# First folds started unseeded, one load for weights 0 and 1, FFN rounding moved to VectorE, tail reordered: a LoRA-conditioned layer with an int8 FFN

### What does this kernel compute?

```python
out  = einsum('btc,oc->bto', x, W_base) + b_base
h    = einsum('btc,erc->bter', x, As)
y    = out + einsum('bter,eor,be->bto', h, Bs, cond) * 2.0
# int8 FFN on y, with the residual
ys   = max(abs(y), axis=tokens' rows) / 127 ; rs = max(abs(rhs), axis=0) / 127
acc  = int(round(y / ys)) @ int(round(rhs / rs))
return x + acc * ys * rs
```

### What does the change do?

At the start, the base weights come in two loads of 512 KB instead of three of 256, 256 and 512 KB; the first holds weights 0 and 1 and stands directly behind the LoRA load. Bank 0 is seeded by a ScalarE copy instead of a TensorE product with the identity. TensorE first makes the parts of folds 2 and 3 that need no base weights (they start their banks unseeded, and VectorE adds the base weights later, as before), then folds 0 and 1, then the rest of 2 and 3. In batch 0 the four roundings of the FFN weights are VectorE operations ahead of the row maxima of tile 1, no longer ScalarE activations, and some of ScalarE's operations around them change places. In the tail the second set of TensorE transposes stands ahead of tile 2's int8 product instead of behind it, tile 3 is multiplied, dequantized, added and stored whole instead of in two column halves, and VectorE dequantizes tiles 2 and 3 before it adds either residual.

```diff
-            def load_weights(i, lo, hi):
-                sp.dma_start(w_base[:, lo:hi], w_base_t[lo:hi].rearrange("k p o -> p k o")).then_inc(w_in[i], 16)
-
             sp.dma_start(lora_sb[:], lora).then_inc(lora_in, 16)
+            sp.dma_start(w_base[:, 0:2].rearrange("p k o -> p (k o)"), w_base_01).then_inc(w_in[0], 16)
             for i in range(2):
-                load_weights(i, i, i + 1)
                 load_first_tiles(i, i, i + 1)
-            load_weights(2, 2, KC)
+            sp.dma_start(w_base[:, 2:KC].rearrange("p k o -> p (k o)"), w_base_23).then_inc(w_in[1], 16)
             sp.dma_start(bias_all[:], bias).then_inc(bias_in, 16)
             load_first_tiles(2, 2, NT)
             for h in range(2):
...
-            sp.wait_ge(last_out_set, 1)
-            sp.dma_start(last_rows[:, 2], out_sb[:, 1, 2]).then_inc(last_stored[2], 16)
-            for h in range(2):
-                cols = slice(h * N // 2, (h + 1) * N // 2)
-                sp.wait_ge(last_out_set, h + 2)
-                sp.dma_start(last_rows[:, 3, cols], out_sb[:, 1, 3, cols]).then_inc(last_stored[3 + h], 16)
+            for t in range(2, NT):
+                sp.wait_ge(last_out_set, t - 1)
+                sp.dma_start(last_rows[:, t], out_sb[:, 1, t]).then_inc(last_stored[t], 16)
 
...
             def fold(f, s, k):
 
                 if isinstance(f, int) and f < 2 * KC:
-                    pe.wait_ge(first_w_seed_set, f - KC + 1)
+                    pe.wait_ge(first_w_seed_set, f - KC + 2)
                 else:
                     wait(pe, w_seed_set, f - 2 * KC + 2)
                 ps = w_ps[k % 2]
...
-            def first_fold_hi(k):
-                seeded = k == 1
-                nc.tensor.matmul(first_w_ps[k][:], a_chunk(a_hi, 0, k), b_hi[:], start=(k > 1), stop=False,
-                                 skip_group_check=seeded)
-                pe.wait_ge(b_lo_set, 1)
-                nc.tensor.matmul(first_w_ps[k][:], a_chunk(a_hi, 0, k), b_lo[:], start=False, stop=False,
-                                 skip_group_check=seeded)
-
-            def first_fold_lo(k):
-                seeded = k == 1
-                pe.wait_ge(a_lo_set, 1)
-                nc.tensor.matmul(first_w_ps[k][:], a_chunk(a_lo, 0, k), b_hi[:], start=False, stop=True,
-                                 skip_group_check=seeded).then_inc(folded, 1)
+            def first_fold(k, a, b, start=False, stop=False):
+                return nc.tensor.matmul(first_w_ps[k][:], a_chunk(a, 0, k), b[:], start=start, stop=stop,
+                                        skip_group_check=k < 2)
 
...
-            pe.wait_ge(ident_set, 1)
-            pe.wait_ge(w_in[0], 16)
-            nc.tensor.matmul(first_w_ps[0][:], ident[:], w_base[:, 0], start=True, stop=False)
             pe.wait_ge(a_hi_set, 1)
             pe.wait_ge(b_hi_set, 1)
-            first_fold_hi(0)
-            first_fold_lo(0)
-            pe.wait_ge(w_seed_set, 1)
-            first_fold_hi(1)
-            first_fold_lo(1)
             for k in range(2, KC):
-                first_fold_hi(k)
-                first_fold_lo(k)
+                first_fold(k, a_hi, b_hi, start=True)
+            pe.wait_ge(b_lo_set, 1)
+            for k in range(2, KC):
+                first_fold(k, a_hi, b_lo)
+            for k in range(2):
+                if k == 0:
+                    pe.wait_ge(first_w_seed_set, 1)
+                else:
+                    pe.wait_ge(w_seed_set, 1)
+                first_fold(k, a_hi, b_hi)
+                first_fold(k, a_hi, b_lo)
+                pe.wait_ge(a_lo_set, 1)
+                first_fold(k, a_lo, b_hi, stop=True).then_inc(folded, 1)
+            for k in range(2, KC):
+                first_fold(k, a_lo, b_hi, stop=True).then_inc(folded, 1)
             first_product_chunk(0, 0)
             first_product_chunk(0, 1)
             first_product_chunk(1, 0)
...
-            def last_int8_product(t, ps, cols=slice(0, N)):
+            def last_int8_product(t, ps):
                 for k in range(KO):
-                    mm = nc.tensor.matmul(ps[:, 0:cols.stop - cols.start], q_t[:, t, k], f_q[:, k, cols],
-                                          start=(k == 0), stop=(k == KO - 1))
+                    mm = nc.tensor.matmul(ps[:], q_t[:, t, k], f_q[:, k], start=(k == 0), stop=(k == KO - 1))
                 mm.then_inc(z_mm, 1)
 
             pe.wait_ge(q_t_in[1], 16 * B)
             last_int8_product(1, w_ps[0])
+            last_transposes(1, NT - 1)
             pe.wait_ge(last_q_t_set, 1)
             last_int8_product(2, w_ps[1])
-            last_transposes(1, NT - 1)
-
             pe.wait_ge(last_q_t_set, 2)
-            last_int8_product(3, y_ps[2], slice(0, N // 2))
-            last_int8_product(3, y_ps[0], slice(N // 2, N))
+            last_int8_product(3, y_ps[2])
 
...
             def first_seed_w(f, k):
 
-                act.wait_ge(w_lo_set, f - 3 if f < KC + 2 else f - 1)
-                act.wait_ge(w_in[min(k, 2)], 16)
+                if f < KC:
+                    act.wait_ge(warmed, 1)
+                else:
+                    act.wait_ge(w_lo_set, f - 3 if f < KC + 2 else f - 1)
+                act.wait_ge(w_in[k // 2], 16)
                 nc.scalar.copy(w_ps[k % 2][:], w_base[:, k]).then_inc(first_w_seed_set, 1)
 
...
-            def quantize_ffn_weights(h):
-                act.wait_ge(f_inv_set, 1)
-                for n in range(2 * h, 2 * h + 2):
-                    nc.scalar.activation(f_round[:, n], f_raw[:, n], ACT.Copy, bias=MAGIC + Q_OFF,
-                                         scale=f_inv[:, n:n + 1]).then_inc(f_round_set, 1)
-
...
             act.wait_ge(lora_in, 16)
             nc.scalar.copy(b_hi[:], b_raw).then_inc(b_hi_set, 1)
             gated_a_hi(0, 0)
+            first_seed_w(0, 0)
             first_tokens_hi(0)
             weights_hi(0, 0, 0)
+            weights_hi(1, 0, 1)
             first_tokens_hi(1)
-            weights_hi(1, 0, 1)
             gated_a_hi(1, 1)
             for k in range(2, KC):
                 weights_hi(k, 0, k)
                 first_seed_w(NT + 2, 2)
                 seed_y(3, 3)
...
+                first_seed_w(NT + 3, 3)
                 seed_y(NT, 0)
                 tokens_hi(0, 1, 0)
-                first_seed_w(NT + 3, 3)
-                quantize_ffn_weights(0)
                 weights_hi(NT + 2, 1, 2)
-                quantize_ffn_weights(1)
                 quantize(1, 1)
+                tokens_hi(0, 1, 1)
                 take_ffn_scales()
                 weights_hi(NT + 3, 1, 3)
                 integers(1, 1)
                 seed_y(NT + 1, 1)
-                tokens_hi(0, 1, 1)
                 take_ffn_weights()
                 quantize(2, 2)
...
-                dve.wait_ge(w_in[2], 16)
+                dve.wait_ge(w_in[k // 2], 16)
                 ps = w_bank(f, k)
...
+            def quantize_ffn_weights():
+                dve.wait_ge(f_inv_set, 1)
+                for n in range(NB):
+                    nc.vector.tensor_scalar(f_round[:, n], f_raw[:, n], f_inv[:, n:n + 1], MAGIC + Q_OFF,
+                                            ALU.mult, ALU.add).then_inc(f_round_set, 1)
+
...
-            dve.wait_ge(w_in[1], 16)
+            dve.wait_ge(w_in[0], 16)
             seed_w(1, 1)
             gate_a(1, 1)
             weights_lo(0, 0, 0)
...
+                quantize_ffn_weights()
                 rows(1, 1)
                 weights_lo(NT + 2, 1, 2)
...
-            def last_dequantize(to, ps, t, nth, cols=slice(0, N)):
+            def last_dequantize(to, ps, t):
                 n = NT + t
-                dve.wait_ge(z_mm, nth)
-                nc.vector.scalar_tensor_tensor(to, ps[:, 0:cols.stop - cols.start], y_scale[:, n:n + 1],
-                                               f_scale[:, cols], ALU.mult, ALU.mult).then_inc(z_set, 1)
+                dve.wait_ge(z_mm, TILES - NT + t + 1)
+                nc.vector.scalar_tensor_tensor(to, ps[:], y_scale[:, n:n + 1], f_scale[:],
+                                               ALU.mult, ALU.mult).then_inc(z_set, 1)
 
             dequantize(TILES - 4, 4)
             dve.wait_ge(out_set, TILES - 4)
-            last_dequantize(z[:, 1], w_ps[0], 1, TILES - 2)
+            last_dequantize(z[:, 1], w_ps[0], 1)
+            last_dequantize(z_last[:, 0], w_ps[1], 2)
+            last_dequantize(z_last[:, 1], y_ps[2], 3)
             dve.wait_ge(x_in[1], 16 * PAIRS)
             dve.wait_ge(stored[3], 16 * (PAIRS - 1))
-            last_dequantize(z_last[:, 0], w_ps[1], 2, TILES - 1)
             dve.wait_ge(z_set, TILES - 1)
             nc.vector.tensor_tensor(out_sb[:, 1, 2], z_last[:, 0], x_res[:, 1, 2], ALU.add).then_inc(last_out_set, 1)
-            for h in range(2):
-                cols = slice(h * N // 2, (h + 1) * N // 2)
-                last_dequantize(z_last[:, 1, cols], (y_ps[2], y_ps[0])[h], 3, TILES + h, cols)
-            for h in range(2):
```

(15 more changed lines are left out.)

### What does the profiler show before the change?

How to read it: one execution, slowest core, us unless ns; L and a number is a source line. 1 busy time by engine, 2 the same in 40 slices (tenths; PEclk the granted TensorE clock), 3 DMA queues, 4 the chain that set the end, 5 groups by cost and what they waited for, 6 DMA issues and landing times.

```text
span 289.8 us, 4556 instructions
## 1 busy us (share of the span) xinstructions
PE 282.1 (97%) x1258; PEld 206.5 (71%) x1258; DVE 206.1 (71%) x411; ACT 193.2 (67%) x346; POOL 180.7 (62%) x149
## 2 busy tenths in 40 slices
PE   7999999999999999999999999999999999999993
PEld 3786777777777777777777777777777777777761
DVE  3886679767687876867877676877767687665456
ACT  4789986667577576658657666766756766665430
POOL 1572586666857657775765866566585665666353
PEclk9999999999999999999999999999999999999998
DMA  7993254968968495766939567593865859345584
GB/s 232 412 425 92 53 166 129 277 193 256 209 209 252 122 306 169 244 191 205 285 109 305 183 206 220 166 324 112 266 223 183 237 150 321 126 127 191 156 298 156
DMA packets 44938, 61.48 MB, mean 212 GB/s; under 512 B 34944, under 2 KB 35200, under 8 KB 40960
## 3 DMA queue, kind: packets, MB, share of 16 engines
q1 hardware_dynamic: 44928, 61.36, 67.0%
HBM read 36.45 MB, written 16.78 MB: 184 GB/s over the span
## 4 chain that ended last, share of the span: by engine, by line
PE 95%; DMA 2%; DVE 1%; SPq 0%; issue 0%; DVEq 0%
PE y_ps L267 20%; PE y_ps L270 20%; PE y_ps L269 20%; PE z_ps L312 18%; PE w_ps L248 5%; PE w_ps L244 5%; PE w_ps L246 5%; DMA w_base<-w_base_t_dram 2%; PE w_ps L394 1%; DVE z_last L685 1%; DVE out_sb L695 0%; PE z_ps L324 0%; PE z_ps L331 0%; DVE w_ps L574 0%; PE w_ps L253 0%
## 5 line engine op out<-in xcount | busy, mean ns | idle before, releaser
L715 POOL TENSOR_TENSOR xt_lo<-xt,xt_hi 128x512 fp32r<-128x512 f32 x64 | 82.1, 1284 | 93.9 <-ACT xt_hi L434 85.8
L267 PE MATMUL y_ps<-w_hi,xt_hi 128*128 128x512 f32 x256 | 100.4, 392 | 0.0
L270 PE MATMUL y_ps<-w_hi,xt_lo 128*128 128x512 f32 x256 | 99.8, 390 | 0.0
L269 PE MATMUL y_ps<-w_lo,xt_hi 128*128 128x512 f32 x256 | 99.6, 389 | 0.0
L439 ACT ACTIVATE q<-y_ps,y_inv 128x512 f32<-128x512 f32 x64 | 44.1, 689 | 64.6 <-DVE y_inv L594 64.6
L724 POOL TENSOR_TENSOR out_sb<-z,x_res 128x512 f32<-128x512 f32 x62 | 80.2, 1295 | 8.1 <-DVE z L601 8.1
L588 DVE TENSOR_REDUCE y_max<-y_ps 128x1 f32<-128x512 f32 x64 | 44.2, 691 | 52.2 <-PE y_ps L270 51.4
L312 PE MATMUL z_ps<-f_q,q_t 128*128 128x512 bf16 x244 | 58.0, 380 | 0.0
L270 PEld LDWEIGHTS y_ps<-w_hi,xt_lo 128*128 128x128 f32 x256 | 48.1, 188 | 10.4
L269 PEld LDWEIGHTS y_ps<-w_lo,xt_hi 128*128 128x128 f32 x256 | 48.1, 188 | 10.2
L267 PEld LDWEIGHTS y_ps<-w_hi,xt_hi 128*128 128x128 f32 x256 | 48.1, 188 | 10.1
(11 more groups left out here) (70 smaller groups left out, 151.6 us busy)
## 6 DMA issues: line engine op xcount, KB each, us to landing
x_res<-x_in_dram SPq DMA_DIRECT2D x16, 1024.0 KB, 6.2
xt<-x_t_dram SPq DMA_DIRECT2D x15, 1024.0 KB, 5.2
out_dram<-out_sb SPq DMA_DIRECT2D x30, 512.0 KB, 3.2
f_raw<-ffn_w_dram SPq DMA_DIRECT2D x2, 512.0 KB, 8.0
q_t<-q_int SPq DMA_TRANSPOSE x62, 2.6
out_dram<-out_sb SPq DMA_DIRECT2D x3, 256.0 KB, 2.0
lora_sb<-lora_dram SPq DMA_DIRECT2D x1, 520.0 KB, 3.3
w_base<-w_base_t_dram SPq DMA_DIRECT2D x2, 256.0 KB, 4.2
```

What stands on the lines that cost most here:

```text
L267: nc.tensor.matmul(ps[:], hi, w_hi[:, s, k], start=(k == 0 and not seeded), stop=False, skip_group_check=seeded)
L269: nc.tensor.matmul(ps[:], hi, w_lo[:, s, k], start=False, stop=False, skip_group_check=seeded)
L270: return nc.tensor.matmul(ps[:], lo, w_hi[:, s, k], start=False, stop=(k == KC - 1), skip_group_check=seeded)
L715: nc.gpsimd.tensor_tensor(xt_lo[:, s, t], xt[:, s, t], xt_hi[:, s, t].bitcast(fp32), ALU.subtract).then_inc(xt_lo_set, 1)
```

### How long did it take before?

| quantity | value |
|---|---|
| time, median of 3 runs | 291.77 us (291.1 to 293.03) |
| the profiled execution's own time | 291.54 us |
| its span in the trace | 289.8 us |
| TensorE (PE) busy | 282.1 us, 97% of the span |
| TensorE weight load (PEld), VectorE (DVE), ScalarE (ACT), GpSimd (POOL) busy | 206.5, 206.1, 193.2, 180.7 us |
| share of the chain that ended last | PE 95%, DMA 2%, DVE 1% |
| mean granted TensorE clock | 0.997 of full speed |
| all waits of TensorE that the trace names | 1.1 us (first memset), 0.9 us (seed of bank 1), 0.7 us (before the FFN transposes), 0.7 us (before the last product) |

### What happened to the run time?

New time over old: 1.0048, so close to no change.

The new kernel takes 293.5 us (median of 19 executions, 291.66 to 294.04), against 291.53 us for the kernel before (19 executions, 291.1 to 293.03). Over all executions the ratio is 1.0048, 95% interval 1.0035 to 1.0061: slower by 0.35 to 0.6%. (The medians alone differ by 0.7%, because the new kernel's executions fall into two groups.) The forecast was 291.2 us in a range of 290.0 to 292.4.

The account below looks back on a forecast made before the run. The prediction took TensorE to bound the kernel, busy 282.1 of 289.8 us. The 0.3 us surviving from the start plus 0.2 from the tail took 0.5 us off 291.77: about 291.2 us, range 290.0 to 292.4.

Parts of the forecast that it names:

- The start: Before the first products: one load for weights 0 and 1 lets TensorE begin 1.5 us earlier; 0.8 us gained.
- The tail: Last product to final store: earlier transposes and whole residual adds clear of GpSimd; 0.2 us gained.
- The step that failed: Before the FFN transposes: VectorE roundings at 0.5 to 0.86 us each, scales copied at 24.35; 0.3 of 0.8 us survives.
- The prediction's own other side: Before the FFN transposes: roundings at 0.86 us each, copy at 25.95, transposes 0.9 us later; 292.4 us; no chance of its own.

Follow-up runs that it names:

- the middle part alone: Kernel before with only batch 0 changed: roundings on VectorE ahead of tile 1's maxima, ScalarE's new order; old start and tail; 293.94 us, ratio 1.0061.
- the second set: The kernel before, unchanged, timed for another 19 executions beside the experiments: 291.32 to 291.96 us.

### Why was the prediction wrong?

**The main cause.** The roundings of the FFN weights were put on VectorE ahead of tile 1's maxima. That made TensorE wait 1.92 us instead of 0.72 before the FFN transposes; and with this longer idle time TensorE's mean clock was lower in 12 of 19 executions, which took another 2 us. With the roundings and ScalarE's order of batch 0 put back and the new start and tail kept, the kernel took 290.51 us; with the roundings still on VectorE but one line later, behind tile 1's maxima, 289.94 us; with the middle part alone put into the kernel before (291.59 us beside it), 293.94 us.

**The start: the right way, with a gain that varies.** The prediction expected one load for weights 0 and 1, and folds begun unseeded, to let the products begin 1.5 us earlier, and 0.8 us to be left of it because GpSimd's rest of token tile 0 would hold them back. In the profiled execution the products began 1.37 us earlier (8.72 instead of 10.09), and TensorE arrived at the FFN transposes at 23.92 instead of 24.57 us: 0.65 us gained. What held the first product was VectorE's w_lo, done at 8.58, and not GpSimd's rest of tile 0, done at 8.36. In the three other traced executions with the new start TensorE arrived at 24.43, 24.59 and 24.39 us: 0.14 us gained, 0.02 lost, 0.18 gained. These executions were 0.43, 0.48 and 0.26 us longer than the medians of their kernels; if that difference lies in the start, the usual gain is 0.4 to 0.6 us. That is an estimate, which no trace shows.

**The tail: right, and undersized.** The prediction gave 0.2 us to the earlier transposes and to residual adds that no longer run beside GpSimd's. From TensorE's first own transposes to the end the trace shows 8.62 us against 9.10: 0.48 us. The adds took 0.68 us each instead of one of 1.35, and the last one ended 0.55 us sooner against those transposes.

**The step that failed: the price of the four roundings on VectorE.** The prediction had the right chain of work: roundings, tile 1's maxima, ScalarE's quantizing, a cast, and the copy of the scales that TensorE waits for. It put that copy at 24.35 us, 0.27 us earlier than before, and so let 0.3 of the start's 0.8 us survive. Worked back by 1.3 us of quantizing and cast (0.69 and 0.62), that copy needs tile 1's inverse scale at about 23.0 us; VectorE takes 1.72 us for it behind the roundings (22.31 to 24.03), which leaves about 2.4 us for the four of them from 18.93. They took 3.38 us, 0.475 to 1.511 us each. So the inverse scale came at 24.03 and the copy at 25.16, and at the transposes 0.55 us were lost where 0.3 should have been gained. The second rounding, at 20.01 us, ran with GpSimd idle and took about 0.47 us. The first and the last began just behind a GpSimd operation (start, us, engine, line, operation, tiles, of the new kernel):

```profile
18.77 1.04 POOL L724 TENSOR_TENSOR f_diag<-ident,f_step 128x512 f32<-128x512 f32 x1 [1.73 <-DVE f_step L595]
...
18.93 1.15 DVE L603 TENSOR_SCALAR f_round<-f_raw,f_inv 128x512 f32<-128x512 f32 x1
...
20.63 1.40 POOL L699 TENSOR_TENSOR xt_lo<-xt,xt_hi 128x512 fp32r<-128x512 f32 x1 [0.83 <-ACT xt_hi L420]
...
20.80 1.51 DVE L603 TENSOR_SCALAR f_round<-f_raw,f_inv 128x512 f32<-128x512 f32 x1
```

The last starts 0.17 us after GpSimd's operation and ends 0.28 us after it, the first 0.16 and 0.27, as if each had stood still in between. The Trainium skill, "SBUF — State Buffer", section "Who interferes with whom", says that such a one-tensor VectorE operation can take a port pair that it shares with GpSimd, and that whichever comes second stands still until the first is done; the trace agrees, with 1.51 us against 0.475. No run took GpSimd's operations away, so this reason rests on the times alone.

The prediction's own other side, roundings at 0.86 us each, put tile 1's scales at 24.0 us, and that was the case that came. Its copy at 25.95 was too late: the copy started 1.13 us behind the inverse scale. (Nor does its 0.9 us fit a start at 25.95, which is 1.33 behind the 24.62 of before.) It should have been the likeliest case, since both GpSimd operations stood in the trace of the kernel before, and the gating operation that gave the price of 0.5 to 0.86 us took 1.08 us in the median of its sixteen occurrences there.

**The step that was missing: what the wait does to the clock.** The prediction has no term for it. With the right size of the wait and the 291.53 us of the kernel before (the prediction had 291.77), the sum is 291.53 - 0.65 + 1.20 - 0.48 = 291.6 us, and seven of the nineteen executions are there, at 291.66 to 291.83. The other twelve are 2 us longer at a mean clock of 0.990 to 0.994. An execution of the kernel before with only the new middle part put in, at a mean clock of 0.991, shows where: behind the 1.92 us without work, the products' matmuls went from 0.23 to 0.43 us each for about 3 us, at a granted clock of 0.61 over the stretch from 27 to 31 us, a loss of 1.56 us. That is the lower of the clock's two levels, 1.2 GHz, for most of the stretch. The Trainium skill, "TensorE: Matmul & The Clock Gate", section "Part 1: The HAM clock gate", names these two states and gives 426.7 and 215.7 ns from start to start of matmuls with 512 columns; the trace agrees, with 0.43 us, and 0.23 for the products or 0.22 for the seven bf16 matmuls put into the wait (1.53 us together). With seven matmuls whose result nobody reads put into the wait, and nothing else changed, the transposes waited as long as ever, but all ten executions kept a clock of 0.996 or more and took 291.59 to 292.3 us. The clock's part is thereby shown apart from the wait's, and it is TensorE's idleness in the wait that brings it on.

**What stays open.** Why some executions keep the clock through the same wait is not shown: the profiled execution of the new kernel waited 1.92 us too, and its products stayed at 0.23 us. No execution of the new kernel was traced while its clock was low, so its 2 us are put down to the stretch seen in the kernel with the middle part alone. That stretch accounts for 1.56 of them; the start, which differed by up to 0.67 us between traced executions, could hold the rest, but no run shows it.

### What carries over to other kernels?

Moving work to an engine with spare time pays only if nothing urgent stands behind it there: look in the trace for what that engine does next, and who waits for it, and put the moved work behind that. Price an operation by what runs beside it at its new place, not by its time alone. And a wait of the engine that bounds the kernel can cost more than its length: if executions fall into groups, sort them by granted clock and look at the stretch right behind the longest wait.

### What was not expected of the hardware?

With a wait of 1.92 us, followed by sixteen light transposes (1.05 us), the mean clock was lower in 12 of 19 executions, and in 3 of 5 of the kernel that had only the new middle part. With the 0.72 us before the change few executions were long (2 of 19, and none of 19 in the second set). Seven matmuls on a constant tile, put into the long wait, kept the mean clock at 0.996 or more in ten of ten.

The gain of the start varies between executions, and so does the time that the first matmuls take. The granted clock reads 1.00 for these microseconds, so only the matmuls' own times show it. In the execution profiled of the new kernel, the matmuls that warm TensorE up ended at 4.77 us, before the first fold could start. In that of the kernel with the roundings back on ScalarE they ran at 0.43 us each to 5.57, with the folds queued behind them, the first weights came later and were copied at 6.14 instead of 5.59 us, and TensorE arrived at the FFN transposes at 24.43: 0.14 us gained, not 0.65. That execution took 290.94 us, the second longest of nine. Its chain (start us, us, what):

```profile
3.87 1.71 PE z_ps L322 x4
5.57 1.40 PE z_ps L246 x4
```

Four warm-up matmuls take 1.71 us here, and the first four of the folds 1.40 us, where the profiled execution of the new kernel needed 1.18. With the seven matmuls put into the wait the first weights were copied at 5.57 us, as early as in the new kernel, but the warm-up was as slow and the first four of the folds took 1.64 us; TensorE arrived at 24.59, and nothing of the start's gain was left. So slow first matmuls can take it by themselves. The chain of that kernel:

```profile
3.87 1.71 PE z_ps L325 x4
5.58 1.64 PE z_ps L246 x4
```
